# Softmax sums on TensorE over all key columns in place of GpSimd's additions of key tiles

**Profiler page.** One profiled execution on the slowest core, in us unless ns is written; L12 is line 12 of the kernel. 1 busy time (PEld: TensorE's weight loads), 2 busy tenths in 40 slices (PEclk: granted clock), 3 DMA queues, 4 the chain that ended last, 5 costly groups with the idle time before them and its releaser, 6 DMA issues.

```text
span 1523.9 us, 24425 instructions
## 1 busy us (share of the span) xinstructions
PE 1318.8 (87%) x10088; PEld 855.0 (56%) x10088; DVE 969.9 (64%) x1441; ACT 393.3 (26%) x521; POOL 676.3 (44%) x935
## 2 busy tenths in 40 slices
PE   6999999788889888988898799879987998799875
PEld 5888887554357435743564366436643664366433
DVE  4888887655847574757575657475757575747563
ACT  2222212112321332133213321332133213321231
POOL 0365566415651474147414731473147314731473
PEclk9999999899999999999999999999999999999988
DMA  6243331557723671467236723572357235723512
GB/s 188 83 147 106 138 111 57 188 171 232 245 63 93 210 265 55 93 208 261 68 100 209 234 72 102 194 242 66 98 194 251 60 97 193 260 55 75 182 51 31
DMA packets 142094, 218.92 MB, mean 144 GB/s; under 512 B 21200, under 2 KB 88272, under 8 KB 141952
## 3 DMA queue, kind: packets, MB, share of 16 engines
q1 hardware_dynamic: 125872, 191.76, 36.4%
q0 software_dynamic: 16112, 25.61, 9.4%
HBM read 183.64 MB, written 33.98 MB: 143 GB/s over the span
## 4 chain that ended last, share of the span: by engine, by line
PE 37%; POOL 25%; DVE 10%; ACT 5%; issue 4%; DMA 0%; POOLq 0%; ACTq 0%; DVEq 0%
POOL qk L892 14%; PE ring L1319 13%; DVE peak L1094 5%; ACT prob L965 4%; PE ring L1232 4%; POOL pool_idle L836 4%; POOL prob L883 3%; PE ring L1247 3%; PE o_bank L55 3%; DVE ring L1089 3%; PE eb L1307 2%; POOL out_rows L872 2%; PE ring L1353 2%; PE sum_bank L1295 2%; PE ring L1218 2%
## 5 line engine op out<-in xcount | busy, mean ns | idle before, releaser
L836 POOL TENSOR_TENSOR pool_idle<-pool_zero 128x1 f32<-128x1 f32 x391 | 112.8, 292 | 669.5 <-ACT prob L965 295.9
L1089 DVE TENSOR_TENSOR ring<-ring,mask 128x512 f32<-128x512 f32 (+1 forms) x96 | 84.2, 877 | 227.5 <-PE ring L1232 227.5
L965 ACT ACTIVATE prob<-ring 128x2048 f32<-128x2048 f32 (+1 forms) x96 | 152.9, 1593 | 238.8 <-PE ring L1251 238.8
L1094 DVE TENSOR_REDUCE peak<-ring 128x4 f32<-128x2048 f32 (+3 forms) x128 | 187.9, 1489 | 3.3
L1112 DVE RECIPROCAL t<-sum_bank 128x256 f32<-128x256 f32 x64 | 109.9, 1738 | 93.6 <-PE sum_bank L1295 93.6
L75 POOL DMA_INDIRECT slots<-entry,row_u x128 | 135.9, 1062 | 37.3 <-issue 37.3
L1319 PE MATMUL ring<-w_h,xo_h 128*128 128x512 f32 x288 | 119.3, 414 | 0.0
L892 POOL TENSOR_TENSOR qk<-qk,prob 128x512 f32<-128x512 f32 x64 | 115.9, 1811 | 0.0
L1197 PE MATMUL ea<-wgu,xeT 128*64 128x384 f32 x512 | 109.1, 505 | 6.7 <-ACT xeT L935 6.7
L1319 PE MATMUL ring<-w_h,xo_l 128*128 128x512 f32 x288 | 114.5, 397 | 0.0
L1319 PE MATMUL ring<-w_l,xo_h 128*128 128x512 f32 x288 | 114.0, 396 | 0.0
(11 more groups left out here) (194 smaller groups left out, 2853.1 us busy)
## 6 DMA issues: line engine op xcount, KB each, us to landing
wgu<-in_w_gate SPq DMA_DIRECT2D x128, 384.0 KB, 5.1
wgu<-in_w_up SPq DMA_DIRECT2D x128, 384.0 KB, 6.2
wdn<-in_w_down SPq DMA_DIRECT2D x64, 768.0 KB, 5.9
x_in<-in_x SPq DMA_DIRECT2D x8, 1024.0 KB, 5.8
xn_rows<-xn SPq DMA_DIRECT2D x8, 1024.0 KB, 4.6
out_rows<-y_out SPq DMA_DIRECT2D x32, 256.0 KB, 2.1
x_rows<-xn_rows SPq DMA_DIRECT2D x8, 1024.0 KB, 13.0
out_rows<-prob POOLq DMA_DIRECT2D x8, 1024.0 KB, 13.4
```

What stands on the lines that cost most here:

```text
L836: nc.gpsimd.tensor_tensor(pool_idle[:, n:n + 1], pool_zero[:, 0:1], pool_zero[:, 1:2], ALU.add)
L965: nc.scalar.activation(prob[:, :, to:to + width], ring[:, :, 0:width], ACT.Exp, scale=SCALE)\
L1089: nc.vector.tensor_tensor(diagonal, diagonal, mask[:, 0:own * P].unsqueeze(1).to_broadcast([P, GH, own * P]), ALU.add)\
L1094: nc.vector.tensor_reduce(peak[:, t], ring[:, :, col:col + width], AX_X, ALU.max)\
```

**Starting point.**

| what | before |
|---|---|
| median of 3 runs | 1529.31 us (1529.28 to 1534.09) |
| the profiled execution's own time | 1525.64 us |
| its span | 1523.9 us |
| TensorE (PE) busy | 1318.8 us, 87% |
| VectorE (DVE) busy | 969.9 us, 64% |
| ScalarE (ACT) busy | 393.3 us, 26% |
| GpSimd (POOL) busy | 676.3 us, 44% |
| granted TensorE clock, mean | 0.97 of full |
| chain that ended last | PE 37%, POOL 25%, DVE 10%, ACT 5% |

**Computes.**

```python
scores = jnp.einsum('bhqd,bhkd->bhqk', q, k) / math.sqrt(HD)
attn = jax.nn.softmax(jnp.where(causal, -jnp.inf, scores), axis=-1)
out = jnp.einsum('bhqk,bhkd->bhqd', attn, v)
...
g = jax.nn.silu(jnp.einsum('ech,ehi->eci', x_ec, w_gate))
u = jnp.einsum('ech,ehi->eci', x_ec, w_up)
y = jnp.einsum('eci,eih->ech', g * u, w_down)
contrib = (y * w_ec[..., None]).reshape(-1, h)
...
x = x + attention(xn) + ffn(xn)
```

**Modification.** The sums are multiplied by ones over all 1280 columns of `prob`, in the same form as the products with v, and GpSimd's additions (`add_keys`, `rest`) are gone. GpSimd's one-column operations ahead of its waits are gone, and its gather of rows stands behind the second scatter. The scaling of the experts' output moves from VectorE to ScalarE. Stage two goes through the sequences for attention in the order 7 to 0, and starts from the transposed tiles `xT` that stage one left of sequence 7, without loading and transposing it; later loads of x are issued earlier.

```diff
-        xo = [sb(f"xo_{a}", [P, KC, S], F32R) for a in "hl"]
+        xo = xT
...
-        qk = sb("qk", [P, 3, H])
-        rest = qk[:].rearrange("p a n -> p (a n)").rearrange("p (h n) -> p h n", h=GH)
+        qk = sb("qk", [P, 2, H])
...
-                sp.dma_start(x_rows[:], xnv[bass.ds(n, 1)].rearrange("o p t c -> p (o t) c")).then_inc(x_in, 16)
-
-            load_x(0)
+                sp.dma_start(x_rows[:], xnv[B - 1 - n]).then_inc(x_in, 16)
+
...
-                    if g == 2 and more:
-                        sp.wait_ge(xo_hi, START + KC * (i + 1))
+                    if g == 1 and more:
+                        if i:
+                            sp.wait_ge(x_full, START + KC * i)
                         load_x(i + 1)
...
-            def take_wait():
-
-                n = next(pool_cells)
-                nc.gpsimd.tensor_tensor(pool_idle[:, n:n + 1], pool_zero[:, 0:1], pool_zero[:, 1:2], ALU.add)
...
-                        if g >= 2 or type(i) is not int or i:
-                            pool.wait_ge(sum_done, START + NG * i + g - 1)
-                            take_wait()
-                        add_keys(g - 1, keys(0, 1), keys(1, 1), rest, 0)
-                        add_keys(g - 1, rest[:, :, 2 * P:], keys(3, 3), rest[:, :, 2 * P:], 1)
                     if 0 < g < NG:
                         scatter(g)
+                    if g:
+                        causal(g - 1, 2)
+                    if 0 < g < NG:
+                        add_expert(g, 1)
                     if g < NG and (g + 2 < PAIRS or more):
                         gather(i, g + 2)
-                    if g:
-                        causal(g - 1, 2)
-                        add_keys(g - 1, rest[:, :, P:], keys(2, 2), rest[:, :, P:], 2)
-                    if 0 < g < NG:
-                        add_expert(g, 1)
...
+                def expert_out(g):
+                    act.wait_ge(ye_full, START + PAIRS * i + g + 1)
+                    act.wait_ge(added, FIRST + 16 * (ADDS * i + 2 * g))
+                    nc.scalar.activation(ye[:], eb[:], ACT.Copy, scale=table[:, i * PAIRS + g, 1:2]).then_inc(ye_ready, 1)
+
...
-                def expert_out(g):
-                    dve.wait_ge(ye_full, START + PAIRS * i + g + 1)
-                    dve.wait_ge(added, FIRST + 16 * (ADDS * i + 2 * g))
-                    nc.vector.tensor_scalar(ye[:], eb[:], table[:, bass.ds(i * PAIRS + g, 1), 1], None, ALU.mult)\
-                        .then_inc(ye_ready, 1)
...
-                def sums(g, q):
-
-                    if q == 0:
+                def sums(g, tiles):
+
+                    if tiles[0] == 0:
                         pe.wait_ge(shift_in, START + NG * i + min(g + 2, NG))
                         if g == NG - 1:
                             pe.wait_ge(o_inv, START + 2 * (NG * i + g))
-                    pe.wait_ge(rest_ready, START + 3 * (NG * i + g) + (3 if q else 1))
-                    for h in range(GH):
-                        moving = rest[:, h] if q else prob[:, h, 0:P]
-                        last = nc.tensor.matmul(sum_bank[h * HD:(h + 1) * HD, q:S if q else P], ones[:], moving,
-                                                start=True, stop=True, skip_group_check=True)
-                    if q:
+                    last = heads(g, sum_bank, lambda t, h: ones[:], tiles)
+                    if tiles[-1] == 2:
                         last.then_inc(sum_done, 1)
...
                 if is_first(i):
                     pe.wait_ge(wo_ready, START + NT)
-                    for k in range(KC):
-                        turn_x(0, k)
...
                         if g >= 2:
-                            values(g - 2, (0,))
-                            sums(g - 2, 0)
-                            values(g - 2, (1, 3))
+                            values(g - 2, (0, 1, 3))
+                            sums(g - 2, (0, 1, 3))
...
-                            sums(g - 2, P)
+                            sums(g - 2, (2,))
...
-                values(NG - 1, (0,))
-                values(NG - 1, (1, 3))
+                sums(NG - 1, (0, 1, 3))
+                values(NG - 1, (0, 1, 3))
                 output(2, range(2))
+                sums(NG - 1, (2,))
                 values(NG - 1, (2,))
-                sums(NG - 1, 0)
-                sums(NG - 1, P)
```

More of the change, by code:

```diff
@@ L64, in build @@
         ident = sbw("ident", [P, P])
+        xT = [sbw(f"xT_{a}", [P, KC, S], F32R) for a in "hl"]
         w_parts = [sbw(f"w_{'hl'[a]}", [P, 4, KC, H], F32R) for a in range(2)]
@@ L68, in build @@
         entry = sbw("entry", [P, 2, NT * TOPK, 2])
-        stage_one(nc, d, ident, w_parts, row_u, entry)
-        stage_two(nc, d, ident, w_parts, row_u, entry)
+        stage_one(nc, d, ident, w_parts, xT, row_u, entry)
+        stage_two(nc, d, ident, w_parts, xT, row_u, entry)
 def list_entry(nc, d, row_u, entry, u, k):
@@ L77, in list_entry, with stage_one @@
         in_=entry[:, u, k, :], in_offset=None)
-def stage_one(nc, d, ident, w_parts, row_u, entry):
+def stage_one(nc, d, ident, w_parts, xT, row_u, entry):
     with ExitStack() as ctx:
@@ L106, in stage_one @@
         xn = sb("xn", [P, NT, H])
-        xT = [sb(f"xT_{a}", [P, KC, S], F32R) for a in "hl"]
         h = sb("h", [P, 2, S])
@@ L586, in _, with stage_two @@
             both(sequence, pe)
-def stage_two(nc, d, ident, w_parts, row_u, entry):
+def stage_two(nc, d, ident, w_parts, xT, row_u, entry):
     with ExitStack() as ctx:
@@ L642, in stage_two @@
         pool_zero = sb("pool_zero", [P, 2])
-        pool_idle = sb("pool_idle2", [P, 64])
         const_in, const_set, pool_const = sem("const_in2"), sem("const_set"), sem("pool_const2")
@@ L657, in stage_two @@
         sum_done = count("sum_done")
-        rest_ready = count("rest_ready")
         o_inv, o_ready, o_hi, o_lo = count("o_inv"), count("o_ready"), count("o_hi"), count("o_lo")
@@ L831, in _ @@
                 list_entry(nc, d, row_u, entry, 1, k).then_inc(lists_done, 16)
-            def take_wait():
-                n = next(pool_cells)
-                nc.gpsimd.tensor_tensor(pool_idle[:, n:n + 1], pool_zero[:, 0:1], pool_zero[:, 1:2], ALU.add)
-            pool_cells = None
             NOW = 2 * PAIRS
@@ L853, in sequence @@
             def sequence(i, more):
-                nonlocal pool_cells, now_count
-                pool_cells = iter(range(pool_idle.shape[1]))
+                nonlocal now_count
                 now_count = iter(range(1 if is_first(i) else 3, NOW + 3))
@@ L884, in causal @@
                                                 pattern=[[0, GH], [1, P]], channel_multiplier=-1).then_inc(masked, 1)
[L886 to L896, removed]
                 if is_first(i):
@@ L907, in sequence @@
                         causal(g - 1, 1)
-                        if g >= 2 or type(i) is not int or i:
-                            pool.wait_ge(sum_done, START + NG * i + g - 1)
-                            take_wait()
-                        add_keys(g - 1, keys(0, 1), keys(1, 1), rest, 0)
-                        add_keys(g - 1, rest[:, :, 2 * P:], keys(3, 3), rest[:, :, 2 * P:], 1)
                     if 0 < g < NG:
                         scatter(g)
+                    if g:
+                        causal(g - 1, 2)
+                    if 0 < g < NG:
+                        add_expert(g, 1)
                     if g < NG and (g + 2 < PAIRS or more):
                         gather(i, g + 2)
-                    if g:
-                        causal(g - 1, 2)
-                        add_keys(g - 1, rest[:, :, P:], keys(2, 2), rest[:, :, P:], 2)
-                    if 0 < g < NG:
-                        add_expert(g, 1)
                 pool.wait_ge(wo_ready, START + NT * (i + 2))
                 pool.wait_ge(added, FIRST + 16 * (ADDS * i + 2 * PAIRS))
-                take_wait()
-                nc.gpsimd.dma_start(ov[bass.ds(i, 1)].rearrange("o p t c -> p (o t) c"), wo_out[:],
+                nc.gpsimd.dma_start(ov[B - 1 - i], wo_out[:],
                                     accum_op=ALU.add).then_inc(added, 16)
@@ L948, in x_high @@
                 def x_high(n, k):
-                    act.wait_ge(x_full, START + KC * n + k + 1)
+                    act.wait_ge(x_full, START + KC * (n - 1) + k + 1)
                     nc.scalar.activation(xo[0][:, k], X_BANKS[k][:], ACT.Copy).then_inc(xo_hi, 1)
@@ L981, in wo_copy @@
                     nc.scalar.activation(wo_out[:, t], wo_bank(t), ACT.Copy).then_inc(wo_ready, 1)
-                if is_first(i):
-                    for k in range(KC):
-                        x_high(0, k)
                 for n in range(len(TILES) - 1):
@@ L995, in sequence @@
                     expert_turned(0, 0)
+                expert_out(0)
                 value(2)
@@ L1009, in sequence @@
                             expert_turned(i, g)
+                    if 0 < g < NG:
+                        expert_out(g)
```

(24 more changed lines are left out.)

**Outcome.** Change in run time: -5.3%.

| what | before | after |
|---|---|---|
| median time (4 runs each) | 1530.69 us | 1449.13 us (1447.42 to 1451.44) |
| span of the profiled execution | 1523.9 us | 1447.4 us |
| granted TensorE clock, mean | 0.970 | 0.987 |

After over before is 0.9465, 95% interval 0.9443 to 0.9487: faster, by about 82 us.

The account below looks back on a forecast made before the run. TensorE was taken to set the pace in stage two, standing still where other engines hold score or sum banks. From 1529.3 us, 27 us for eight sequences and 5 us at the start gave 1497 us, between 1466 and 1519.

Parts of the forecast that it names:

- TensorE's wait for the additions: In stage two, TensorE's wait once a head group for GpSimd's additions of key tiles was to go: 7.3 us a sequence.
- more columns for the sums: Stage two's sums over 1280 columns were to take 57.8 us longer over 32 groups, 7.2 us a sequence.
- wait for the maxima ahead of the transposed scores: New columns and earlier maxima from VectorE were to remove 3.3 of TensorE's 5.3 us wait a sequence in stage two.
- start of stage two: Tiles left by stage one replace the load of x, awaited 11.1 us, and four rounds of transposes; 5 us gain counted.
- These two cancel: In stage two, 7.3 us a sequence of ended waiting for additions was set against 7.2 us of added sum columns.
- VectorE held by GpSimd: A 128x16 shift took 1.78 us, ending only with GpSimd's addition and making maxima late; that delay should go.
- The rival, that waits only change their name: Four score banks circle between engines, so stage two's 58 us of columns are paid in full: about 1582 us; slower given 0.06.
- The scaling on ScalarE and the dropped one-column operations: Moving the experts' scaling and dropping GpSimd's small operations counted as nothing, since TensorE waits for neither.

**Why the prediction was wrong.**

The main cause of the 82 us is that TensorE no longer stands still for GpSimd's additions of key tiles, nor for what those additions held up. With the sums moved to TensorE alone, and everything else as before, the kernel took 1450.9 us, against 1449.1 us for the whole change and 1530 us before. In the traces TensorE stood still 82.4 us less in stage two and worked 4.1 us more: the 37.4 us of added columns were nearly made up for, for the most part by work that no longer ran at half clock. The clock by itself, with the waits still there, is worth about 17 us: with the additions still waited for and useless products put into the wait, the kernel took 1513.0 us at a mean granted clock of 0.987 instead of 0.970. The other 62 us or so of what the moved sums gave are waits that ended, less the columns that came.

The forecast was 1497 us, a gain of 32 us. Its direction was right, and so, nearly, was the size of the wait that it started from. In the table the maxima are those that VectorE takes of the scores; the shifts are the negated maxima, which TensorE transposes into the bank of the sums; the masks are GpSimd's zeroing of the causal corner; the exponentials are ScalarE's. By terms, over eight sequences:

| term | forecast | measured |
|---|---|---|
| TensorE's wait for the additions | -58 us | -53.8 us |
| more columns for the sums | +58 us | +37.4 us (43.8 to 81.2 us) |
| wait for the maxima ahead of the transposed scores | -26 us | -6.5 us (42.9 to 36.4 us) |
| wait ahead of the transposes of the shifts | not counted | -18.1 us (19.0 to 0.9 us) |
| wait for the masks | not counted | -12.9 us (to nothing) |
| waits for the exponentials | not counted | +12.5 us (5.4 to 17.9 us) |
| half clock | not counted | about -27 us of work (an estimate) |
| start of stage two | -5 us | +1.8 us (first scores at 334.74 instead of 332.98 us) |

The measured terms come to -67 us of the 76.5 us between the two profiled spans; the products with v (5.0 us shorter) and smaller waits, which changed by under 3 us each, make up most of the rest.

- **"These two cancel" is the step that failed.** The forecast set the wait for the additions, at its own length, against the columns of the sums, and called the balance nothing. The measured balance of these two terms is a gain of 16 us, and behind the wait stood 31 us of other waits and the half clock, all put at nothing. The columns were oversized by 20 us: the sums of before have two lines in the profile, 30.5 us for the last 384 queries and 13.3 us for the first 128, and only the first was taken; and the products with v that served as the measure took 88.3 us, the sums in the same form 81.2 us. Half clock is not the reason for that: with the wait filled and the clock mended the products with v still took 88.3 us, and 83.0 us with the sums moved alone. By shape one product takes as long in either (617 and 615 ns at 512 columns); 24 of them now stand in a row, where sums used to come in between, and probably overlap more, which no run shows by itself.
- **The clock was left out, the largest term that was put at nothing.** The mean granted clock of 0.970 stood in the table, but not where it fell. It fell to 0.51 for 6.2 us behind a wait for an addition of 2.0 us at the end of the sequence. Estimated from the means, (1 - 0.970) x 1523.9 us = 46 us of work was lost before and (1 - 0.987) x 1447.4 us = 19 us after. With the filled wait alone 17 us came back in time.
- **The gain that the forecast counted on was looked for in the wrong place.** The new columns were to fill TensorE's wait for the row maxima, and 26 us of it were to go. Of its 42.9 us, 17.6 us stood ahead of the first of a group's three rounds of transposed scores, where most of the new columns stand, and 8.2 us of these went; the other 9.4 us are ahead of each sequence's first group, which has no sums in front. The 25.2 us ahead of the other two rounds became 26.9 us. The forecast put too much here and too little elsewhere, so part of its errors cancelled.
- **VectorE held by GpSimd: right that it was held, wrong in what that cost.** The shift, a 128x16 operation that negates the maxima and ended only with the addition, was to make the maxima late. It went from 1387 ns in the mean to 182 ns, but what became free was chiefly the next step: the reciprocal of the sums behind it ended sooner, and the transposes of the shifts, which need the bank that it reads, stopped waiting. With the sums moved alone the shift took 191 ns and that wait was 1.1 us; with the additions kept and the clock mended they were 1394 ns and 19.1 us. No run took the shift's delay alone. Additions of the same size that nobody read, put where they do not meet the shift, cost 3.8 us (1452.9 us), so it is not GpSimd's load as such.
- **The masks were not counted.** GpSimd did a group's last mask behind additions. Without them it comes early, and TensorE's 12.9 us of waiting for it are gone.
- **The rival, that waits only change their name, holds for 12.5 us**: the exponentials are now waited for more. It was far from the whole.
- **The start gave nothing.** The tiles left by stage one did replace a load and four rounds of transposes, but GpSimd's sixteen list entries, at 1.27 us from one to the next, and the table read behind them set the pace: VectorE waited for the table until 313.4 us. Stage two also began 4.6 us later than before, and 3.6 us later in the run with the unread additions, but at the old time with the sums moved alone. By an estimate from windows of stage one, about 3.4 us of the 4.6 us is clock: 0.97 from 150 to 200 us, 0.99 to 250 us and 0.92 to 267 us, where it was 1.00 before. Why it fell there is open.
- **The scaling on ScalarE and the dropped one-column operations counted as nothing**, and the whole of what is left beside the sums is 1.8 us, within the spread.

**What to carry to other kernels.**

When an engine with a fixed list of work waits in the middle of it for a slow helper, doing the helper's sum itself in extra columns can be cheaper than the wait, even on the busiest engine. Price the wait with everything that stands behind it: the helper's next instruction (here the masks), the third engine that the helper holds up, and the clock that falls after it. For a price of columns, add all lines of the old work. Before new work is counted as filling a wait, look whether it stands directly ahead of that wait in the list. And look at the clock by stretches, not by its mean.

**What was not expected of the hardware.**

- A TensorE that had worked only 3.67 of 6.20 us, the last 2.0 us of them a wait, then ran 6.2 us at 0.51 of its clock. Sixteen products of 128 columns that nobody reads, put into each wait for an addition, kept the clock at 1.00 there and made the whole kernel 1.1% faster.
- GpSimd's additions stretched a VectorE operation of 16 elements a partition from 182 to 1387 ns in the mean, and one of 512 elements from 691 to 1795 ns. With the additions taken away and nothing else on VectorE changed, they took 191 and 727 ns.
